# A layer with gated cross-attention and a mixture of experts: every token through every expert, or through its two

**Profiler page.** One profiled execution on the slowest core, in us unless ns is written; L12 is line 12 of the kernel. 1 busy time (PEld: TensorE's weight loads), 2 busy tenths in 40 slices (PEclk: granted clock), 3 DMA queues, 4 the chain that ended last, 5 costly groups with the idle time before them and its releaser, 6 DMA issues.

```text
span 413.8 us, 9614 instructions
## 1 busy us (share of the span) xinstructions
PE 346.9 (84%) x3074; PEld 228.7 (55%) x3074; DVE 330.0 (80%) x916; ACT 226.6 (55%) x527; POOL 272.7 (66%) x255
## 2 busy tenths in 40 slices
PE   0817876976999799978997899789978998799995
PEld 0707873453756466645664566456645765465564
DVE  3264886979788978897889888988899789878865
ACT  1125865544864395538553756366636664574552
POOL 1132548984778567946795669566965696569763
PEclk9999998899999999999999999999999999999999
DMA  4294310000000000000000000000000000000000
GB/s 130 60 274 112 94 67 0 2 3 0 2 2 25 0 0 0 25 0 0 0 25 0 0 0 25 0 0 0 25 0 0 0 25 0 0 0 25 2 2 27
DMA packets 16295, 9.85 MB, mean 24 GB/s; under 512 B 984, under 2 KB 16280, under 8 KB 16280
## 3 DMA queue, kind: packets, MB, share of 16 engines
q1 hardware_dynamic: 14600, 9.00, 7.6%
q10 hardware_dynamic: 1680, 0.68, 0.6%
HBM read 7.57 MB, written 2.10 MB: 23 GB/s over the span
## 4 chain that ended last, share of the span: by engine, by line
POOL 26%; DVE 26%; issue 18%; PE 14%; SPq 6%; ACT 6%; DMA 2%; POOLq 1%; DVEq 1%; ACTq 0%
POOL hid_lo L339 17%; POOL expo L333 7%; DVE hid L731 5%; DVE x L668 3%; SPq L246 3%; SPq L254 3%; DVE x_all L746 3%; ACT hn L489 2%; DVE weight L721 2%; DVE chosen L715 2%; ACT silu L511 2%; DMA ctx_in<-in_ctx 2%; DVE sum_two L720 2%; DVE proj L657 2%; DVE sum_two L717 2%
## 5 line engine op out<-in xcount | busy, mean ns | idle before, releaser
L339 POOL TENSOR_TENSOR hid_lo<-hid,hid_hi 128x512 f16<-128x512 f32 x144 | 167.6, 1173 | 70.2 <-ACT hid_hi L520 67.7
L731 DVE SCALAR_TENSOR_TENSOR hid<-up_ps,silu 128x512 f32<-128x512 f32 x144 | 98.4, 689 | 34.8 <-ACT silu L511 15.9
L520 ACT CAST hid_hi<-hid 128x512 f16<-128x512 f32 x144 | 88.3, 614 | 66.3 <-DVE hid L731 66.3
L511 ACT ACTIVATE silu<-gate_ps 128x512 f32<-128x512 f32 x144 | 85.2, 592 | 62.0 <-PE gate_ps L976 61.6
L990 PE MATMUL y_ps<-w_hi,hid_hi 128*128 128x128 f16 x576 | 100.1, 219 | 0.5 <-DVE x_all L746 0.3
L991 PE MATMUL y_ps<-w_lo,hid_hi 128*128 128x128 f16 x576 | 100.1, 219 | 0.0
L992 PE MATMUL y_ps<-w_hi,hid_lo 128*128 128x128 f16 x576 | 100.1, 219 | 0.0
L974 PE MATMUL up_ps<-hT_hi,w_hi 128*128 (+1 forms) x144 | 55.6, 386 | 31.8 <-DVE hid L731 30.6
L746 DVE SCALAR_TENSOR_TENSOR x_all<-y_ps,weight,x_all 128x128 f32 (+1 forms) x256 | 71.7, 343 | 7.5 <-PE y_ps L992 6.9
L990 PEld LDWEIGHTS y_ps<-w_hi,hid_hi 128*128 128x128 f16 x576 | 56.3, 98 | 8.8 <-POOL hid_lo L339 1.2
L991 PEld LDWEIGHTS y_ps<-w_lo,hid_hi 128*128 128x128 f16 x576 | 56.3, 98 | 7.3
(11 more groups left out here) (133 smaller groups left out, 484.8 us busy)
## 6 DMA issues: line engine op xcount, KB each, us to landing
out<-x_all SPq DMA_DIRECT2D x8, 256.0 KB, 2.3
x_all<-in_x SPq DMA_DIRECT2D x3, 512.0 KB, 20.1
ctx_in<-in_ctx SPq DMA_DIRECT2D x8, 154.0 KB
w_f<-in_L_ffn_w_gate SPq DMA_DIRECT2D x2, 384.0 KB, 3.9
w_f<-in_L_ffn_w_up SPq DMA_DIRECT2D x2, 384.0 KB, 4.6
w_f<-in_L_ffn_w_down SPq DMA_DIRECT2D x2, 384.0 KB, 5.7
x_all<-in_x SPq DMA_DIRECT2D x2, 256.0 KB, 5.3
gain<-in_L_xattn_gamma ACTq DMA_DIRECT2D x1, 256.0 KB, 16.5
```

Source lines behind the costliest of these rows:

```text
L339: pool.tensor_tensor(hid_lo[:, k % NBUF, c, :], hid[:, (C * k + c) % HBUF, :], hid_hi[:, k % NBUF, c, :], ALU.subtract).then_inc(hid_lo_re ...
L511: act.activation(silu[:, b, :], gate_ps[c][:, :], ACT.Silu, scale=1.0 / (ACT_SCALE * W_SCALE)).then_inc(silu_ready, 1)
L520: act.copy(hid_hi[:, k % NBUF, c, :], hid[:, (C * k + c) % HBUF, :]).then_inc(hid_hi_ready, 1)
L731: dve.scalar_tensor_tensor(out=hid[:, (C * k + c) % HBUF, :], in0=up_ps[c][:, :], scalar=HID_SCALE / (ACT_SCALE * W_SCALE), in1=silu[:, b, :],
```

**Timings so far.**

| what | us |
|---|---|
| time, median of 3 runs (lowest, highest) | 414.2 (413.99, 415.31) |
| span of the profiled execution | 413.8 |
| PE (TensorE matmul) busy | 346.9 (84%) |
| DVE (VectorE) busy | 330.0 (80%) |
| POOL (GpSimd) busy | 272.7 (66%) |
| ACT (ScalarE) busy | 226.6 (55%) |

**Task.**

```
x = x + tanh(g_xattn) * xattn(layernorm(x), ctx)      # scores, softmax, context, projection, layernorm
h = layernorm(x)
scores = softmax(h @ gate_w)                            # 4096 x 8
topk_w, topk_idx = top_k(scores, 2);  topk_w /= sum(topk_w) + 1e-20
for e in range(8):
    hid = silu(h @ w_gate[e]) * (h @ w_up[e])           # 128 -> 256
    y = y + w_per_expert[:, e:e+1] * (hid @ w_down[e])  # the weight is 0 for experts that were not picked
shared = silu(h @ ws_gate) * (h @ ws_up) @ ws_down
x = x + tanh(g_ffn) * (y + shared)
```

**Change tried.** The order of the front part is new: one software pipeline over the 8 groups does attention, projection, residual, norm, logits and routing. The shared expert stays dense, on all tokens. The routed experts leave the group loop. Each token's normalized row, with its two weights and its number, is written twice to a table in DRAM, once for each pick, by an indirect DMA (64 of them, 128 rows each) at a place that a rank computed on TensorE gives: rows of one expert stand together. The two picks have a list each; 39 tiles of 128 rows per list cover the worst case, 78 in all, and unused tiles read a spare region. Then a loop over pairs of tiles loads 128 rows a tile from the table into one of 8 slots, transposes them, runs gate, up and down with the weights of the tile's expert (TensorE reads its number into a register), scales the rows by the routing weight and adds them to the output in DRAM by an indirect accumulating DMA, which drops the rows of padding by a bounds check. What follows is the diff, cut to the table and the pair loop.

```diff
+    K = 2
+    REGION = N_TOK + P
+    LIST = (E + 1) * REGION
+    ROW = 144
+    NT = B + E - 1
+    NTILES = K * NT
+    NPAIRS = NTILES // 2
+    SLOTS = 8
...
+        sorted_d = nc.dram_tensor("sorted_rows", [K * LIST, ROW], F32).ap()
+        hs = sb("hs", [P, SLOTS, ROW])
+        ysb = sb("ysb", [P, SLOTS, H])
+        def slot_uses(n):
+            return n // SLOTS + 1
...
# SyncE
+            def load_rows(n, at):
+                if n == 0:
+                    sp.wait_ge(scattered[0], 16 * B)
+                    sp.wait_ge(pads_in, 16 * KE)
+                    sp.wait_ge(spare_in, 16 * K)
+                if n == NT:
+                    sp.wait_ge(scattered[1], 16 * B)
+                if n >= SLOTS:
+                    sp.wait_ge(added[n % SLOTS], 16 * (slot_uses(n) - 1))
+                sp.dma_start(hs[:, n % SLOTS, :], sorted_d[bass.ds(at, P), :]).then_inc(row_in[n % SLOTS], 16)
...
# GpSimd
+            def scatter(t, k):
...
+                pool.indirect_dma_start(sorted_d[:, :],
+                                        bass.IndirectOffsetOnAxis(ap=place_i[:, t, k:k + 1], axis=0),
+                                        hrow[:, t, :], None).then_inc(scattered[k], 16)
...
+            def add_rows(n):
+                if n == 0:
+                    pool.wait_ge(stored, 16 * G)
+                if n == NT:
+                    for i in range(SLOTS):
+                        pool.wait_ge(added[i], 16 * len(range(i, NT, SLOTS)))
+                pool.wait_ge(rows_ready, n + 1)
+                s = n % SLOTS
+                pool.indirect_dma_start(out_rows,
+                                        bass.IndirectOffsetOnAxis(ap=hs[:, s, COL_ID:COL_ID + 1].bitcast(I32), axis=0),
+                                        ysb[:, s, :], None, compute_op=ALU.add, bounds_check=N_TOK - 1,
+                                        oob_is_err=False).then_inc(added[s], 16)
+            for n in range(NTILES):
+                add_rows(n)
...
# ScalarE
+            def pair_silu(q):
+                act.wait_ge(gate_in_ps, q + 1)
+                if q >= 2:
+                    act.wait_ge(hid_ready, q - 1)
+                act.activation(silu_c[:, q % 2, :], pair_gate[q % 2][:, :], ACT.Silu,
+                               scale=LOGIT_SCALE).then_inc(silu_ready, 1)
+            def pair_high(q):
+                act.wait_ge(hid_ready, q + 1)
...
+                act.copy(hid_hi_c[:, q % 3, :], hid_c[:, q % 2, :]).then_inc(hid_hi_ready, 1)
+            def pair_out(q):
+                act.wait_ge(y_in_ps, q + 1)
+                for t in range(2):
+                    n = 2 * q + t
+                    k, s = n // NT, n % SLOTS
+                    if n >= SLOTS:
+                        act.wait_ge(added[s], 16 * (slot_uses(n) - 1))
+                    act.mul(ysb[:, s, :], pair_y[q % 2][:, tile_cols(t)],
+                            hs[:, s, COL_W + k:COL_W + k + 1]).then_inc(rows_ready, 1)
+            gT_high(0)
+            for q in range(NPAIRS + 2):
+                if q + 1 < NPAIRS:
+                    gT_high(q + 1)
+                if q < NPAIRS:
+                    pair_silu(q)
+                    pair_high(q)
+                if q >= 2:
+                    pair_out(q - 2)
...
# VectorE
+            gT_low(0)
+            for q in range(NPAIRS):
+                if q + 1 < NPAIRS:
+                    gT_low(q + 1)
+                pair_hid(q)
+                pair_low(q)
...
# TensorE
+            def pair_transposes(q):
...
+                for t in range(2):
+                    n = 2 * q + t
+                    pe.wait_ge(row_in[n % SLOTS], 16 * slot_uses(n))
+                    ins = pe.transpose(pair_T[q % 2][:, tile_cols(t)], hs[:, n % SLOTS, 0:H], ident[:, :])
+                ins.then_inc(gT_in_ps, 1)
...
+            def pair_gate_up(q, es):
...
+                    for t in range(2):
+                        for c in range(C):
+                            o = bank[:, (C * t + c) * P:(C * t + c + 1) * P]
+                            wh = expert_w(w_hi, es[t], part, slice(c, D, C))
+                            wl = expert_w(w_lo, es[t], part, slice(c, D, C))
+                            gh, gl = gT_hi[:, q % 2, tile_cols(t)], gT_lo[:, q % 2, tile_cols(t)]
+                            pe.matmul(o, wh, gh, start=True, stop=False)
+                            pe.matmul(o, wh, gl, start=False, stop=False)
+                            ins = pe.matmul(o, wl, gh, start=False, stop=True)
+                    ins.then_inc(done, 1)
...
+            pair_transposes(0)
+            for q in range(NPAIRS + 2):
+                if q + 1 < NPAIRS:
+                    pair_transposes(q + 1)
+                if q < NPAIRS:
+                    _, experts[q] = nc.values_load_multi_w_load_instructions(
+                        tab_e[0:1, 2 * q:2 * q + 2], engines=[mybir.EngineType.PE], min_val=1, max_val=E,
...
+                    pair_gate_up(q, experts[q])
+                if q >= 2:
+                    pair_down(q - 2, experts[q - 2])
```

More of the change, by code:

```diff
@@ L10 @@
 F16 = mybir.dt.float16
+I32 = mybir.dt.int32
 P = 128
@@ L127, in flamingo_gated_layer @@
[L127 to L139, removed]
@@ new lines, in flamingo_gated_layer @@
+        picked = sb("picked", [P, NB, TB, K, E], F16)
+        below2 = sb("below2", [P, TB, E])
+        top2 = sb("top2", [P, TB])
+        expo = sb("expo", [P, TB, E])
+        e2 = sb("e2", [P, TB])
+        sum_all = sb("sum_all", [P, TB])
+        den = sb("den", [P, TB])
+        tile_sum = sb("tile_sum", [P, KE])
+        seen = sb("seen", [P, 2, KE], F16)
+        place = sb("place", [P, TB, K, E])
+        place_f = sb("place_f", [P, TB, K])
+        place_i = sb("place_i", [P, B, K], I32)
@@ L201, in flamingo_gated_layer @@
         logit_in_ps = sem("logit_in_ps")
-        logit_read = sem("logit_read")
+        picks_ready = sem("picks_ready")
         below_ready = sem("below_ready")
         expo_ready = sem("expo_ready")
+        seen_ready = sem("seen_ready")
+        rank_in_ps = sem("rank_in_ps")
+        rank_read = sem("rank_read")
+        weights_ready = sem("weights_ready")
+        place_ready = sem("place_ready")
+        ids_ready = sem("ids_ready")
+        scattered = [sem(f"scattered{k}") for k in range(K)]
+        total_in_ps = sem("total_in_ps")
+        pad_tab_ready = sem("pad_tab_ready")
+        tab_ready = sem("tab_ready")
+        pad_src_ready = sem("pad_src_ready")
+        pads_in = sem("pads_in")
+        spare_in = sem("spare_in")
+        sh_gate_in_ps = sem("sh_gate_in_ps")
+        sh_up_in_ps = sem("sh_up_in_ps")
+        sh_silu_ready = sem("sh_silu_ready")
+        sh_hid_ready = sem("sh_hid_ready")
+        sh_hi_ready = sem("sh_hi_ready")
+        sh_lo_ready = sem("sh_lo_ready")
+        sh_y_in_ps = sem("sh_y_in_ps")
+        sh_added = sem("sh_added")
+        stored = sem("stored")
+        row_in = [sem(f"row_in{i}") for i in range(SLOTS)]
+        gT_in_ps = sem("gT_in_ps")
+        gT_hi_ready = sem("gT_hi_ready")
+        gT_lo_ready = sem("gT_lo_ready")
         gate_in_ps = sem("gate_in_ps")
@@ L268, in _ @@
             load_x(1)
-            load_ctx(1, 1)
-            for n in range(2, len(x_parts)):
-                load_x(n)
+            load_ctx(1)
+            load_x(2)
             load_weights(0)
+            load_x(3)
+            load_x(4)
             load_weights(1)
[L275 to L280, removed]
+            load_ctx(2)
@@ L281, in _ @@
             load_weights(2)
-            with sp.Fori(2, G // 2) as pair:
-                load_ctx_pair(pair)
+            load_ctx(3)
             load_weights(3)
+            load_ctx(4)
+            load_ctx(5)
+            load_ctx(6)
+            load_ctx(7)
+            sp.wait_ge(pad_src_ready, 2)
+            for k in range(K):
+                lo = k * LIST + E * REGION
+                sp.dma_start(sorted_d[lo:lo + (E - 1) * P, :].rearrange("(n p) c -> p n c", p=P),
+                             pad_rows[:, :].unsqueeze(1).to_broadcast([P, E - 1, ROW])).then_inc(spare_in, 16)
@@ L286, in store @@
             def store(g):
-                sp.wait_ge(y_added, 1 + NE * (g + 1))
-                sp.dma_start(out_d[:, bass.ts(g, T), :], x_v[:, bass.ts(g, T), :]).then_inc(stored, 16)
-            with sp.Fori(0, G) as g:
+                sp.wait_ge(sh_added, g + 1)
+                sp.dma_start(out_d[:, g * T:(g + 1) * T, :], x1_v[:, g * T:(g + 1) * T, :]).then_inc(stored, 16)
+            for g in range(3):
                 store(g)
+            sp.wait_ge(pad_tab_ready, 1)
+            _, pad_at = nc.values_load_multi_w_load_instructions(
+                tab_pad[0:1, :], engines=[mybir.EngineType.SP], min_val=0, max_val=K * LIST - P,
+                skip_runtime_bounds_check_because="a region has room for every token and one tile more")
@@ new lines, in _ @@
+            for i in range(KE):
```

(295 more changed lines are left out.)

1089 lines of the change are left out of this document (467 added, 622 removed).

**Forecast.** The prediction took the pair loop to be bound by ring latency: 35 turns of about 12.5 us, 437 us, plus 25 for the first four pairs, 120 and 35 ahead, drain 8, sum 625; predicted 620 us, range 510 to 730.

**Outcome.** Run time went up by 71.9%.

The kernel after took 713.4 us (median of 4 runs, 712.65 to 714.55) against 414.75 us (413.99 to 416.9): a ratio of 1.719, 95% interval 1.713 to 1.724. The change makes the kernel slower by 299 us.

The account below looks back on a forecast made before the run.

Parts of the forecast that it names:

- a ring of latency: Pair loop: with 8 slots, transposes of pair q+1 need the slots of pair q-3, so latency sets the pace.
- the front: Everything ahead of the pair loop: 120 us attention with normalizing and routing, 35 us rest of dense expert and scatters.
- the turn of the ring: Pair loop, from one pair's down product to transposes reusing its slots: about 12.5 us, 35 turns, 437 us.
- The throughput argument: Routed experts: 9,984 rows in place of 32,768 would take 95 us at the old rate, winning by far.
- the two issues of POOL and the landing: Accumulating store in a turn: two indirect issues estimated 2.5 us, landing of the accumulation estimated 3 us.
- The load back: Load of table rows into the freed slot, in each turn: 2.3 to 2.6 us.
- scaling and transposes: Within a turn: two scalings 0.7 us, transposes about 0.6 us.
- the doubled term: 24 gate and up matmuls in a turn: 1.3 us, up to double if the idle PE loses clock.
- The second term: Front, ahead of the pair loop: the rest of the dense expert and the scatters, 35 us.
- The 120 us: Front: attention with all normalizing and routing, about 120 us; the old kernel's attention takes about 60 without routing.
- the start of the loop and the drain: Pair loop's first four pairs, 25 us, and the drain at the kernel's end, 8 us.
- The strongest way to a faster kernel that the prediction named: Pair loop: short, overlapped issues and landings, 5.5 us a pair, 370 us in all; faster by over 0.3% given 0.06.

**Why the prediction was right: a ring of latency, with its length and the front sized too small.**

The prediction was 620 us (510 to 730), slower; measured were 713.4 us against 414.75. The direction and the mechanism held; two sizes were low, the front and the turn of the ring.

**The main cause is that the loop over the pairs of expert tiles is a ring through DRAM that nothing overlaps.** The prediction had the ring so, and the trace shows it: the transposes of a pair need a row slot, a slot is free once the accumulating store of the pair four before has landed, and TensorE makes that pair's down product immediately ahead of those transposes. With 8 slots a turn took 13.40 us in which no engine was over 40% busy, and TensorE waited 294 us for rows in all. With 16 slots, the buffers moved to memory that is no longer read and nothing else of the work changed, a pair took 4.01 us and the whole kernel 385.5 us: 328 us less than with 8, more than the 299 us that the change lost, and 7% faster than the kernel before (414.5 us on the same chip, one run each). With 10 slots a pair took 6.76 us, half a turn, and the kernel 478.8 us.

**The throughput argument was right, and did not matter at 8 slots.** The prediction said that 9,984 rows in place of 32,768 would win by far if rates alone counted. With 16 slots the 78 tiles did run in about 175 us, where the loop of the old kernel needs 313 for eight dense experts (64 passes of 4.9 us). That is less of a win than the 95 us at the old rate promised: a pair of tiles then costs TensorE 4.0 us, 3.1 of them from its first product to the next transposes (24 gate and up, 12 down, each with 128 columns) and the rest transposes and the gap behind them.

**The turn was forecast as 12.5 us and measured 13.40.** Term by term, from one turn of the trace: the two issues of POOL and the landing, forecast 2.5, for which the kernel before had no row, and 3, took 5.2 (the first issue with its gap 1.86, then 3.35 from the second's issue to its landing, which holds that issue). The load back was forecast at 2.3 to 2.6 and took 1.8; scaling and transposes were forecast at 1.3 and show with 0.9. The gaps between one engine and the next came to 1.3 us, where 0.5 was set aside for register loads. Most was missing at the products: 1.3 us for gate and up, doubled if the clock fell, and 1.3 for the hidden tile, beside which the 12 down products run; the stretch took 4.0. The clock did fall, to a granted 0.50 with a product every 0.107 us, and the doubled term would have met it. But full clock doesn't bring 1.3 us either: with 16 slots and a granted clock of 1.00 the 24 gate and up products took 2.1 us and all 36 took 3.3, with a gap behind every three of them. So products and gaps were 2.2 us too short and issues, load, scaling and transposes about 1.3 too long, and it is partly luck that the turn came out so near. 35 turns: 469 us where 437 were forecast. At full clock the products would give back an estimated 0.9 us a turn; half clock comes with the ring's own idle time and is not its cause: it was full again with 16 slots.

**The step that failed is the front: 155 us forecast, 209 measured.** The prediction took 120 us for attention with norms and routing of all groups and 35 for the rest of the dense expert and the scatters. The second term was right: the last pick came at 174 us and the first row could be loaded at 208. The 120 us are what failed: they took 174. Routing goes two groups at a time, and its rounds of scatters start 30.5 us apart in the trace (104.05, 134.39 and 165.12), so 15 us a group, with no engine over 57% busy between 12 and 174 us: that looks like a chain and not a load. GpSimd's queue is in it: 8 scatters of a group take 10 us (1.26 us each, back to back), and the norms for ScalarE stand in the same queue; ScalarE waited 26 us for their bias, up to 8.4 at once. No run tested how much of the 54 us that explains, so the cause of this step stays open. The last 32 scatters ran back to back from 165 to 207 us, and only as they ended could the first row be loaded. The front misses 54 us, the turns 32; the start of the loop and the drain, forecast at 25 and 8 us, took 13 and 21, together about right by luck. That is all of the 87 us between the forecast's sum of 625 and the span of 712. With 16 slots the front is as long (first store at 222.32 us, against 222.35) and makes over half of the kernel.

**The strongest way to a faster kernel that the prediction named** was that issues and landings are so short and so overlapped that a pair takes 5.5 us, 370 us in all. The overlap is what it takes: with 16 slots pairs of 4.0 us gave 385.5. Shorter issues and landings alone do not reach it: with the accumulation taken out of the store (landing 2.3 in place of 3.3 us, issue 0.98 in place of 1.56) the kernel still took 656.5 us.

**What to carry to other kernels.**

Where a buffer is handed round through a store and a load, count the iterations between the last engine that needs it and the first that needs it again, in each engine's program order; if none lies between, the latency of store and load is paid in every turn, however idle the engines are. A turn's length divided by the time that the busiest engine needs for an iteration is the number of iterations over which the turn must be spread: 13.4 / 4.0 = 3.4 here, so four. With 8 slots it was spread over one pair, with 10 over two, with 16 over five; 14 slots, four pairs, were not run. When memory for more buffers is short, look first for tensors that are dead by then.

**What the hardware showed that was not expected.**

Making the indirect store of 128 rows of 512 bytes an accumulating one costs at both ends: 1.56 against 0.98 us on GpSimd for the issue, 3.3 against 2.3 us from issue to landing. The profile also counts 13,280 packets on the software queue against 4,544 with the plain store, for the same rows.

The Trainium skill's page "DMA: Bandwidth & Descriptors", in the section "Anatomy of one DMA — SWDGE (gpsimd) path", fits a DMA that GpSimd issues with 2.0 us plus the bytes at 436 GB/s. For 64 KB that gives an estimate of 2.15 us. The plain indirect store's 2.3 us agrees; the accumulating one's 3.3 does not, and the measurement decides.

Keeping TensorE busy in the wait did not give it the higher clock at the products that matter. After 100 extra products at the higher clock came 4 us with 2.9 us of waiting and two transposes; the next products began at the higher clock and fell to half rate within 1.5 us (granted clock 0.95, then 0.50), although the mean granted clock from 300 to 400 us had risen to 0.81.

At full clock a pair's products did not start 0.055 us apart as in the kernel before, but 0.087 us on average, with a gap behind every three. So a spacing read from products with fixed weights was no price for products whose weights a register picks; what the gap is, no run here shows.
